# Edge passes of a four-layer graph network: sums written in place, gathers dealt out one by one, first pass reordered, dense fetches released five scatter groups early

## The edit

- The sums go from PSUM into the group's own columns of `rows_val` or `rows_dst`, and the scatters read them there; the two `y` buffers and the waits for their reuse are gone.
- The gathers of the three later passes are counted one indirect DMA at a time. `first` groups (4, 9, 10 in place of 4, 6, 7) are gathered ahead of the first scatter, and the rest is dealt over 21, 19 and 18 gaps.
- In the first pass the layer norm of a group moves one slot earlier on ScalarE and VectorE, the transposes on TensorE move ahead of the table products, the first one-hot row of a group is made and scaled in the slot before, and its last table maximum is taken in the slot after.
- SyncE starts the dense fetches of `x`, `s1` and `s2` once scatter group 19 of the last pass has landed (`LATE` = 5 groups before the end); the dense buffers keep clear of the last 20 columns. The fetch of `s3`, the last table, still waits for all scatters.

The diff, cut: the edits that only pass the new target to `put_y`, and wrap a condition, are left out.

```diff
@@ -151,8 +151,8 @@
         rr = sb("rr", [P, U])
 
 
-        ar_y, ar_far = 0, U * P
-        ar_sc = 2 * U * AW
+        ar_oh, ar_far = 0, U * P
...
 
-        y = [cut(ar_y + k * U * AW, U, AW) for k in range(2)]
-        oh = cut(ar_y, U, P)
+        oh = cut(ar_oh, U, P)
...
@@ -325,8 +324,9 @@
         assert TURNS > 2
         D_COUNTS = dict(s2=8, x1=8, s3=8, h1=2, xn4=2, h2=2, hT1=2, hT2=2, hT4=2, u1=2, u2=2,
                         o=4, s1=4, squares=1)
-        rows = [t[:, :, :].rearrange("p c f -> p (c f)")[:, 0:CH * C] for t in (RS, RD, RV)]
-        cap = CH * C
+        LATE = 5
+        cap = (CH - U * LATE) * C
+        rows = [t[:, :, :].rearrange("p c f -> p (c f)")[:, 0:cap] for t in (RS, RD, RV)]
         spot = 0
...
@@ -470,7 +470,7 @@
                         spread(l1, g, R_PART, KPB[:, g % 2, :])
                     if k is not None and g < FILLS:
                         fill(k, g)
-            hold(*l3.due("scat", 64 * G))
+            hold(*l3.due("scat", 64 * (G - LATE)))
 
             def base_of(n):
                 return bases[n.number] if isinstance(n.number, int) else n.number * ROWS
@@ -502,6 +502,8 @@
                 if (n := g(0)) is not None:
                     fetch(n)
                 if (n := g(LD - 2)) is not None:
+                    if isinstance(n.number, int) and n.number == 0:
+                        hold(*l3.due("scat", 64 * G))
                     if n.from_number(8):
                         hold(dd["osb"], n.number - 7)
                     sp.dma_start(B("s3", n), rows_of(S3, base_of(n))).then_inc(d_in3[n.residue], 16)
...
@@ -559,52 +561,58 @@
             pool.wait_ge(sm["hsum"], 1)
             pool.partition_all_reduce(hall[:, :], hsum[:, :], P, bass.bass_isa.ReduceOp.add).then_inc(sm["allsum"], 1)
 
-            def scatter(ph, g, table_ap, width):
+            def scatter(ph, g, table_ap, sums, width):
 
                 hold(*ph.due("ysb", g + 1))
                 if g > 0:
                     hold(*ph.due("scat", 64 * g))
                 for u in range(U):
-                    pool.indirect_dma_start(out=table_ap, out_offset=at(col_of(idxO, g, u)), in_=y[g % 2][:, u, 0:width],
+                    pool.indirect_dma_start(out=table_ap, out_offset=at(col_of(idxO, g, u)), in_=sums[:, U * g + u, 0:width],
                                             in_offset=None, compute_op=ALU.add).then_inc(ph["scat"], 16)
 
             hold(s_zero[0], 16 * FILLS)
             for g in range(G):
                 hold(*l0.due("oidx", g + 1))
-                scatter(l0, g, S0, C)
+                scatter(l0, g, S0, RV, C)
             hold(*l0.due("scat", 64 * G))
 
-            def gather1(g):
-                if g >= 2:
-                    gathered(l1, "gs", g - 2)
-                    gathered(l1, "gd", g - 2)
-                if g >= 3:
-                    hold(*l1.due("took", g - 2))
-                gather(l1, "gs", g, rows_at(RV, g), C, S0, srcI)
-                gather(l1, "gd", g, gB[g % 3], C, S0, dstI)
-
-            def gather2(g):
-                if g >= 2:
-                    gathered(l2, "gs", g - 2)
-                gather(l2, "gs", g, rows_at(RD, g), C, S1, srcI)
-
-            def gather3(g):
-                if g >= 2:
-                    gathered(l3, "gs", g - 2)
-                gather(l3, "gs", g, rows_at(RV, g, AW), AW, S2, srcI)
-
-            for ph, zero, rows_in, target, width, lead in ((l1, s_zero[1], gather1, S1, C, 4),
-                                                           (l2, s_zero[2], gather2, S2, AW, 6),
-                                                           (l3, s_zero[3], gather3, S3, C, 7)):
-                for g in range(lead):
-                    rows_in(g)
-                hold(zero, 16 * FILLS)
-                for g in range(G):
-                    if ph is l1:
-                        hold(*l1.due("oidx", g + 1))
-                    scatter(ph, g, target, width)
-                    if g + lead < G:
-                        rows_in(g + lead)
+            def gather_one(ph, name, g, u, buf, width, table_ap, idx):
+                if u == 0 and g >= 2:
+                    hold(*landed(ph, name, g - 2))
+                pool.indirect_dma_start(out=buf[:, u, 0:width], out_offset=None, in_=table_ap,
+                                        in_offset=at(col_of(idx, g, u))).then_inc(ph[name, g % 4], 16)
+
+            def gather1(k):
+                g, u = k // (2 * U), k % (2 * U)
+                if u < U:
+                    gather_one(l1, "gs", g, u, rows_at(RV, g), C, S0, srcI)
+                else:
+                    if u == U and g >= 3:
+                        hold(*l1.due("took", g - 2))
+                    gather_one(l1, "gd", g, u - U, gB[g % 3], C, S0, dstI)
+
+            def gather2(k):
+                gather_one(l2, "gs", k // U, k % U, rows_at(RD, k // U), C, S1, srcI)
+
+            def gather3(k):
+                gather_one(l3, "gs", k // U, k % U, rows_at(RV, k // U, AW), AW, S2, srcI)
+
+            for ph, zero, one_in, per, target, sums, width, first, gaps in (
+                    (l1, s_zero[1], gather1, 2 * U, S1, RD, C, 4, 21), (l2, s_zero[2], gather2, U, S2, RV, AW, 9, 19),
+                    (l3, s_zero[3], gather3, U, S3, RD, C, 10, 18)):
+                done = 0
+                for g in range(-1, G):
+                    if g >= 0:
+                        if ph is l1:
+                            hold(*l1.due("oidx", g + 1))
+                        scatter(ph, g, target, sums, width)
+                    goal = min(per * G, per * first + per * (G - first) * (g + 1) // gaps)
+                    for k in range(done, goal):
+                        one_in(k)
+                    done = goal
+                    if g < 0:
+                        hold(zero, 16 * FILLS)
+                assert done == per * G
                 hold(*ph.due("scat", 64 * G))
 
             def rows_at_base(n):
...
 
-                def scaled(u):
-                    act.wait_ge(*p0.due("f1", U * b + u + 1))
-                    act.activation(ohv[:, u % 2, :], f1[:, u % 2, :], ACT.Copy, scale=ml[:, b % 2, u:u + 1])                        .then_inc(p0["ohvs"], 1)
+                def scaled(g, u):
+                    if g is not None:
...
@@ -659,49 +670,44 @@
                     cp(qs[:, u, :], pb[:, 2 + u, KV:KV + QW]).then_inc(p0["copied"], 1)
 
                 if b is not None:
-                    act.wait_ge(*p0.due("rs", b + 1))
-                    norm_relu(wA, rows_at(RS, b), mv, 0)
                     act.wait_ge(*p0.due("oh", b + 1))
                     act.activation(oh16, oh, ACT.Copy, scale=ABSENT).then_inc(p0["oh16s"], 1)
-                    scaled(0)
-                if d is not None:
-                    copies(0)
-                if b is not None:
-                    scaled(1)
-                if d is not None:
-                    copies(1)
-                if b is not None:
-                    norm_relu(wB, rows_at(RD, b), mv, U).then_inc(p0["xn"], 1)
-                if d is not None:
-                    copies(2)
-                if b is not None:
-                    scaled(2)
+                copies(0)
+                scaled(b, 1)
+                copies(1)
                 if a is not None:
                     act.wait_ge(*p0.due("var", a + 1))
                     root(sd[:, :], mv[:, 1, :]).then_inc(p0["sd"], 1)
-                if d is not None:
-                    copies(3)
-                if b is not None:
-                    scaled(3)
+                scaled(b, 2)
+                if a is not None:
+                    if a > 0:
+                        act.wait_ge(*p0.due("xT", a))
+                    act.wait_ge(*p0.due("rs", a + 1))
+                    norm_relu(wA, rows_at(RS, a), mv, 0)
+                copies(2)
+                scaled(b, 3)
+                copies(3)
+                if b is not None:
                     act.wait_ge(*p0.due("xT", b + 1))
                     cp(hTA[:, :, :], bank(0))
                     cp(hTB[:, :, :], bank(1)).then_inc(p0["hT"], 1)
+                if a is not None:
+                    norm_relu(wB, rows_at(RD, a), mv, U).then_inc(p0["xn"], 1)
+                scaled(a, 0)
 
             in_slots(act_p0, 2)
 
             act.wait_ge(sm["shifted"], 1)
             act.activation(scores, scores, ACT.Exp).then_inc(sm["exp"], 1)
 
-            def put_y(ph, g, b):
+            def put_y(ph, g, sums, b):
                 act.wait_ge(*ph.due("y", g + 1))
-                if g >= 2:
-                    act.wait_ge(*ph.due("scat", 64 * (g - 1)))
-                cp(y[g % 2][:, :, 0:C], bank(b)).then_inc(ph["ysb"], 1)
+                cp(rows_at(sums, g), bank(b)).then_inc(ph["ysb"], 1)
 
             for g in range(G):
...
-                        act.wait_ge(*l2.due("scat", 64 * (d - 1)))
                     for k in range(2):
-                        last = cp(y[d % 2][:, 2 * k:2 * k + 2, :],
```

(78 more changed lines are left out.)

## What the kernel has to compute

```python
edge_index = jnp.stack([src, dst])
h = relu(layernorm(x))
# layer 0: attention over the edges (row, col = src, dst)
q, k, v = (h @ Wq.T + bq), (h @ Wk.T + bk), (h @ Wv.T + bv)      # each as (n, H, HD), H = 8
scores = einsum('ehd,ehd->eh', q[row], k[col]) / sqrt(HD) + edge_weight[:, None]
scores = scores + mean(h[col] - h[row], -1, keepdims=True) @ Wd.T + bd
attn = softmax(scores, axis=0)
x = x + zeros.at[row].add(v[col] * attn) @ Wo.T + bo
# layer 1: an edge MLP, summed at dst, then a node MLP
h = relu(layernorm(x))
edge_new = relu(concat([h[src], h[dst]]) @ We1 + be1) @ We2 + be2
agg = segment_sum(edge_new, dst)
x = x + h + relu(concat([h, agg]) @ Wn1 + bn1) @ Wn2 + bn2
# layer 2: weights by a segment softmax of edge_weight over dst
h = relu(layernorm(x))
ew = exp(edge_weight - segment_max(edge_weight, dst)[dst])
agg = segment_sum((ew / segment_sum(ew, dst)[dst])[:, None] * h[src], dst)
neigh = agg / (norm(agg) + 1e-9)
x = x + layernorm(relu((h + neigh) @ W1 + b1) @ W2 + b2) * gamma + beta
# layer 3: mean of the neighbours
h = relu(layernorm(x))
x = x + concat([h, segment_sum(h[src], dst) / clip(count, 1)]) @ W_out.T + b_out
```

## Baseline

| | us |
|---|---|
| median of three runs | 2894.64 (2882.31 to 2895.46) |
| the profiled execution, its own time | 2898.14 |
| its span | 2896.6 |
| TensorE busy | 2218.2 (77%) |
| VectorE busy | 2019.9 (70%) |
| ScalarE busy | 1543.6 (53%) |
| GpSimd busy | 1415.2 (49%) |
| granted TensorE clock, mean | 0.875 |

### Profiler output for the unedited kernel

One profiled execution on the slowest core, in us unless ns is written; L12 is line 12 of the kernel. 1 busy time (PEld: TensorE's weight loads), 2 busy tenths in 40 slices (PEclk: granted clock), 3 DMA queues, 4 the chain that ended last, 5 costly groups with the idle time before them and its releaser, 6 DMA issues.

```text
span 2896.6 us, 39787 instructions
## 1 busy us (share of the span) xinstructions
PE 2218.2 (77%) x9950; PEld 1406.5 (49%) x9950; DVE 2019.9 (70%) x8151; ACT 1543.6 (53%) x4384; POOL 1415.2 (49%) x1209
## 2 busy tenths in 40 slices
PE   3888876552777776555537888399999999999997
PEld 2444433221444444454534444166666666666664
DVE  6888864441666664444426766289999999999996
ACT  2655531111444443222214544289898888888995
POOL 6775005666787887777866887411111111111110
PEclk9888878885998888677768989699999999999997
DMA  6565415535899734567332333457777777777772
GB/s 188 178 179 164 125 52 119 118 58 78 150 147 144 119 57 89 143 158 171 52 39 46 54 52 50 100 156 190 190 180 178 179 187 182 185 181 181 179 188 59
DMA packets 410600, 379.75 MB, mean 131 GB/s; under 512 B 34630, under 2 KB 309817, under 8 KB 410425
## 3 DMA queue, kind: packets, MB, share of 16 engines
q1 hardware_dynamic: 305401, 260.74, 32.1%
q0 software_dynamic: 105024, 117.20, 26.6%
HBM read 195.77 MB, written 182.04 MB: 130 GB/s over the span
## 4 chain that ended last, share of the span: by engine, by line
PE 39%; POOL 21%; issue 13%; DVE 12%; DMA 9%; ACT 5%; POOLq 0%; DVEq 0%; SPq 0%; ACTq 0%
PE pb L1001 7%; PE pb L1031 4%; POOL sum_weighted L568 4%; PE pb L1047 4%; PE pb L853 4%; DMA sum_attention<-area,idxO 3%; POOL sum_mean L568 3%; POOL sum_attention L568 3%; POOL rows_val L538 3%; PE pb L842 3%; POOL rows_dst L538 3%; POOL sum_edge_mlp L568 3%; PE pb L1072 3%; PE pb L1074 2%; PE pb L901 2%
## 5 line engine op out<-in xcount | busy, mean ns | idle before, releaser
L795 ACT ACTIVATE rows_dst<-rows_src,rows_val 128x128 f32<-128x128 f32 x1176 | 472.6, 487 | 1.6 <-DVE rows_val L1496 1.6
L616 POOL DMA_DIRECT2D rows_src<-sum_attention x98 | 84.9, 866 | 536.4 <-DMA rows_src<-in_x 517.6
L633 ACT ACTIVATE area<-pb 128x512 f32<-128x512 f32 (+1 forms) x175 | 88.2, 533 | 407.3 <-DMA sum_attention<-area,idxO 215.3
L621 POOL DMA_DIRECT2D out_x<-rows_dst x98 | 85.6, 874 | 326.8 <-DVE rows_dst L1506 313.1
L1425 DVE BATCH_NORM_STATS2 rows_val<-rows_src 128x6 f32<-128x128 f32 x1176 | 236.5, 277 | 11.0 <-DMA rows_src<-sum_attention 10.8
L1031 PE MATMUL pb<-ident,rows_dst 128*128 128x128 f32 x1176 | 183.8, 280 | 67.3 <-ACT rows_dst L795 44.9
L1001 PE MATMUL pb<-w,rows_dst 128*128 128x256 f32 x784 | 223.6, 408 | 0.0
L568 POOL DMA_INDIRECT sum_attention<-area,idxO x100 | 158.7, 1587 | 121.3 <-DMA sum_attention<-area,idxO 77.9
L636 ACT ACTIVATE sd<-mv,eps 128x4 f32<-128x4 f32 (+1 forms) x125 | 37.0, 296 | 305.7 <-DVE mv L1095 305.7
L845 PE MATMUL pb<-bias_parts,ones 3*128 3x512 bf16 x246 | 99.3, 404 | 123.6 <-ACT hTA L630 114.5
L568 POOL DMA_INDIRECT sum_mean<-area,idxO x100 | 160.2, 1602 | 58.4 <-issue 27.7
(11 more groups left out here) (235 smaller groups left out, 6283.0 us busy)
## 6 DMA issues: line engine op xcount, KB each, us to landing
sum_weighted<-zeros SPq DMA_DIRECT2D x18, 1430.0 KB
rows_src<-sum_weighted SPq DMA_DIRECT2D x98, 260.0 KB, 4.1
sum_attention<-bo_b SPq DMA_DIRECT2D x18, 1408.0 KB
sum_edge_mlp<-zeros SPq DMA_DIRECT2D x18, 1408.0 KB, 7.3
sum_mean<-zeros SPq DMA_DIRECT2D x18, 1408.0 KB, 7.5
rows_src<-in_x SPq DMA_DIRECT2D x98, 256.0 KB, 3.5
rows_dst<-sum_edge_mlp SPq DMA_DIRECT2D x98, 256.0 KB, 3.5
rows_src<-sum_attention POOLq DMA_DIRECT2D x98, 256.0 KB, 4.0
```

Of the source, the lines that this page charges most:

```text
L633: return act.activation(o, i, ACT.Copy)
L795: ins = act.activation(o[:, u, :], i[:, u, :], func, scale=m[:, 2, t:t + 1], bias=m[:, 3, t:t + 1])
```

## A guess before measuring

It took TensorE and VectorE together to bound the first edge pass, and POOL's indirect DMAs the later ones. Terms of 30 + 5 + 10 + 7 = 52 us off 2895 gave 2843 us, range 2812 to 2878.

## On the chip

Change in run time: -1.2%.

The kernel takes 2859.86 us with the change (median of four runs, 2855.04 to 2862.72) against 2895.05 us (2882.31 to 2902.16) without it: ratio 0.9882, with a 95% interval of 0.9844 to 0.9919. That is 35 us less, where 52 us less was forecast.

What follows compares the result with a forecast made beforehand.

Steps and rivals of the forecast that it cites:

- TensorE's 17.6 us of idle time in 150 us: First edge pass, 150 to 300 us: TensorE idle before the table products until ScalarE scaled one-hot rows; most would go.
- counted 30 us: First edge pass: gain from normalizing a slot earlier and scaling the first one-hot row earlier; 46 us at most.
- VectorE's 83%: First edge pass: VectorE's busy share, said to leave room for the gain counted there but not for more.
- two moves: First edge pass: normalize a slot earlier and scale the first one-hot row in the slot before; 30 us together.
- steady part stays: Dense sweep: only its start gains, by 7 us; the steady part of the sweep was to stay as it was.
- the 7 counted: Dense sweep's start: early fetches remove the 2.54 us fetch of x and shrink the 7.81 us adding DMA; 7 us.
- 10 us from the gathers that fill POOL's wait for ScalarE: Last edge pass: scatters waited 15.3 us for ScalarE, nearly all at the start; twelve earlier gathers fill that gap.
- the larger lead brings nothing in the pass before it: Third and fourth passes: twelve more gathers ahead of the first scatter (12 us) come back one for one.
- The 5 us for the attention pass: Later passes: gain given to sums in place, which take away ScalarE's waits for landings, 215.3 us in the attention pass.
- ScalarE's waits for landings hide behind POOL: Attention pass: ScalarE's 215.3 us of waits are hidden, as POOL waits 77.9 us for the same landings and keeps doing so.

## Looking back

### Why the prediction was right in the outcome and wrong in several of its terms

The time, 2859.86 us, lies in the range of 2812 to 2878 us and the kernel is faster by 1.2%, as forecast; it is 17 us above the 2843 us named. Errors on both sides partly cancel: the first pass gave 15 us more than counted, and the attention pass, the two passes behind it and the dense sweep gave 35 us less. That the time lies in the range is in part luck.

**The main cause: the reordered first pass, by TensorE's clock.** With the first pass of the change put alone into the kernel before, the kernel went from 2890.92 to 2870.47 us and its first scatter from 432.6 to 380.5 us; the whole change without it is worth only 0.35% (ratio 0.9965). The step of the prediction said that the pass was bound by TensorE and VectorE together, that TensorE's 17.6 us of idle time in 150 us would mostly go, and counted 30 us. The term was mis-sized and its mechanism was another. Traces with the old order of the pass had their first scatter at 432.6, 418.6 and 424.0 us, those with the new one at 379.7 to 380.5 us: 38 to 53 us, 45 us in the mean. TensorE's idle time did not go (28.8 us in 200 against 23.0); it was cut up. With one idle stretch of up to 2.6 us in each slot the granted clock swung between 1.2 and 2.4 GHz, 0.80 of full speed in the mean; with two of 1.0 us at the most it stayed at 2.4 GHz, and the 128x396 matmul fell from 613 to 495 ns. A wait put in, of 2.6 us in the mean at each slot, brought the clock back to 0.83 and the matmul to 618 ns with the order otherwise kept, though the idle time in sum was hardly more (31.3 us against 28.8). The kernel with that wait took 2945.66 us. The Trainium skill, in "TensorE: Matmul & The Clock Gate", Part 1, says that the gate goes by how busy TensorE has been lately and that its setting is binary, a half or the full rate; the records of this kernel show just these two levels. The prediction held VectorE's 83% to be a limit near by. It is the limit now, at 97% busy, and leaves the pass about where it is.

**What in the new order does it.** The prediction named two moves, the norm a slot earlier and the first one-hot row a slot earlier. With that row put back into its own slot, the kernel took 2858.63 us at a clock of 1.00, the same as the change. So what is left carries the gain: the norm a slot earlier, its transposes ahead of the table products, and the last table maximum in the slot after. Which of the three does it was not tried. Before, ScalarE waited for the scales at the start of each slot, 34.4 us in 13 waits within 200 us, and behind the norm came the copy of one-hot rows for which TensorE waited its 23.0 us in 13. The moved row stood behind that copy.

**The dense sweep, "steady part stays": the step that failed.** Its start gained as forecast in kind: the fetch of x left the chain, and the first adding DMA took 4.29 us, not 7.81. From the start of the last scatter to that DMA it took 4.0 to 4.2 us in traces with the early fetches and 6.5 to 6.8 us in those without, and from that DMA to the first adding store 58.4 to 61.1 us against 61.7 to 64.7 us. Together that is 6 us of the 7 counted. But the sweep became 18 us longer, where its steady part was to stay. All of it lies in the nine slots in which the loop of eight groups jumps back, 111.8 us before and 131.9 us after: there VectorE stopped a second time, 1.42 us, within a run of statistics whose data was ready. With 232 empty instructions put on VectorE ahead of the last pass, where it idles anyway, this gap was gone and the kernel took 2838.27 us, 21.6 us less. Of the places of the loop's first instruction that were tried, 5081, 5105 and 5289 have no second gap, and all four kernels in which it is instruction 5057 have it. In these four the DMA queue that fetches instructions moved six packets of 8192 bytes from turn to turn, and in the others five. The first pass's edit moved the loop by 24 instructions and thereby gave back 20 of its own 45 us. The Trainium skill, in "Runtime: NRT & Kernel Launch", section "Instruction fetch mechanics", says that code is fetched in blocks of 256 instructions, two of which are held, and that a jump to a block not held waits for a fetch. The traces agree in kind: each turn has a gap of some 2 us at the jump (1.8 to 3.8 us) and packets of that queue beside it, and the second gap comes 14 instructions on in one place of the loop and not in the others. They differ in the size: a packet holds 128 instructions of 64 bytes. The exact place of a block's edge was not measured.

**Later passes.** For the last pass the prediction counted 10 us from the gathers that fill POOL's wait for ScalarE. It was nearly right: from its first gather to its last scatter the pass took 342.8 to 345.0 us with the old deal of gathers and 334.0 to 338.2 us with the new one, 8 us less in the mean, and the wait went from 15.3 to 0.3 us. The new deal and the sums in place always ran together, so that the deal alone does this is not shown. That the larger lead brings nothing in the pass before it also held (336.8 to 342.7 us against 342.1 to 343.5). The 5 us for the attention pass had the wrong sign: 264.0 to 269.2 us with `y` buffers, 270.5 to 274.3 us with sums in place. That ScalarE's waits for landings hide behind POOL was right: all 215.3 us of them went, and the pass did not get shorter. Why the pass goes some 6 us slower with its sums in the wide buffer stays open.

**The sum as it was.** By means over the traces: 45 (first pass) + 8 (last pass) + 6 (start of the sweep) - 6 (attention pass) - 4 (the two passes between) - 20 (loop turns) = 29 us, against 35 us measured; the difference lies within what the first pass alone varied at a swinging clock, 14 us.

### What to carry to other kernels

Where the granted clock of a busy TensorE is below 1.00, look for the longest idle stretch in its pattern, not only for the sum of idle time: here one long stretch was cut into two short ones, the sum did not shrink, and every matmul got faster. When a loop's slots are the same but for the one at the jump, compare that slot first after any edit ahead of the loop; a few empty instructions, on an engine that idles there, test in one run whether the place of the code is what costs, and the rows of the instruction queue show a fetch more or less. Count instructions in the compiled program and not in the source for that.

### What the runs showed that was not expected

- The place of VectorE's 408-instruction loop is worth 21.6 us of 2860, more than any part of the change but the first pass.
- Idle time of TensorE rose from 23.0 to 28.8 us in 200 us while the pass became 45 us shorter.
- The queue that fetches instructions moved 128 packets in the kernel before and 137 with the change: one of 8192 bytes more at each of the nine turns of the dense loop.
- The first pass at a swinging clock spread over 14 us between traces of the same order of work (418.6 to 432.6 us); at a steady clock the spread was 0.8 us (379.7 to 380.5 us).
